# A four-layer decoder on one core: three norms begun inside the stage ahead of them, and layer 3's cross attention ended batch by batch

**Profiler page.** One profiled execution on the slowest core, in us unless ns is written; L12 is line 12 of the kernel. 1 busy time (PEld: TensorE's weight loads), 2 busy tenths in 40 slices (PEclk: granted clock), 3 DMA queues, 4 the chain that ended last, 5 costly groups with the idle time before them and its releaser, 6 DMA issues.

```text
span 1370.0 us, 19005 instructions
## 1 busy us (share of the span) xinstructions
PE 1286.9 (94%) x6986; PEld 717.3 (52%) x7006; DVE 697.7 (51%) x1913; ACT 529.3 (39%) x1228; POOL 259.0 (19%) x338
## 2 busy tenths in 40 slices
PE   7999999958999999999999888999999899889999
PEld 4764444447744444556456644444555477555443
DVE  5744333334556433577567554633567487335433
ACT  3454222224335222256246325433345456234233
POOL 0115000150102200000000102499623423000000
PEclk9999999969979999999999969999889989997999
DMA  7000100100000110100000000010210001000100
GB/s 284 1 1 19 51 23 23 50 1 2 3 0 1 33 33 17 47 1 1 1 1 2 1 1 1 20 42 16 82 43 2 1 1 55 0 0 1 46 31 15
DMA packets 8266, 32.65 MB, mean 24 GB/s; under 512 B 1296, under 2 KB 2416, under 8 KB 7536
## 3 DMA queue, kind: packets, MB, share of 16 engines
q1 hardware_dynamic: 8176, 31.46, 6.4%
HBM read 30.67 MB, written 0.52 MB: 23 GB/s over the span
## 4 chain that ended last, share of the span: by engine, by line
PE 89%; DVE 7%; ACT 2%; issue 1%; POOL 1%; DMA 0%; POOLq 0%; SPq 0%; DVEq 0%; ACTq 0%
PE bank L212 82%; PE bank L621 3%; DVE arena L1230 1%; PE bank L1784 1%; PE bank L648 1%; DVE arena L3286 1%; PE bank L804 0%; PE bank L1093 0%; DVE arena L1933 0%; PE bank L2124 0%; DMA early_params<-in_params_l0a 0%; ACT hidden L2242 0%; PE bank L1816 0%; DVE arena L447 0%; DVE peaks L3275 0%
## 5 line engine op out<-in xcount | busy, mean ns | idle before, releaser
L2701 DVE TENSOR_TENSOR arena<-arena,bank 128x512 f32<-128x512 f32 (+1 forms) x240 | 160.6, 686 | 286.5 <-PE bank L212 168.0
L212 PE MATMUL bank<-arena 128*32 128x16 f32 (+14 forms) x1972 | 251.0, 419 | 23.6 <-DVE arena L1933 4.7
L212 PE MATMUL bank<-h,expert_weights 128*128 128x512 f32 (+1 forms) x536 | 264.5, 599 | 0.0
L212 PE MATMUL bank<-arena,expert_weights 128*128 128x512 f32 (+1 forms) x480 | 237.8, 593 | 0.8
L212 PEld LDWEIGHTS bank<-arena 32*128 32x128 f32 (+5 forms) x1972 | 146.7, 193 | 90.5 <-issue 31.6
L212 PEld LDWEIGHTS bank<-h,expert_weights 128*128 128x128 f32 (+1 forms) x536 | 101.0, 190 | 125.3 <-issue 122.3
L212 PEld LDWEIGHTS bank<-arena,expert_weights 128*128 128x128 f32 (+1 forms) x480 | 91.0, 190 | 109.3 <-issue 95.2
L2590 ACT ACTIVATE arena<-bank 128x512 f32<-128x512 f32 (+1 forms) x112 | 66.8, 597 | 198.1 <-PE bank L212 198.1
L212 PE MATMUL bank<-scaled_h,expert_weights 128*128 128x512 f32 x168 | 85.8, 592 | 0.0
L2590 ACT ACTIVATE arena<-bank,params_l3f 128x512 f32<-128x512 f32 x64 | 44.0, 687 | 71.0 <-PE bank L212 71.0
L2590 ACT ACTIVATE arena<-bank,params_l2f 128x512 f32<-128x512 f32 x64 | 43.5, 687 | 66.1 <-PE bank L212 66.0
(11 more groups left out here) (358 smaller groups left out, 1826.1 us busy)
## 6 DMA issues: line engine op xcount, KB each, us to landing
expert_weights<-in_l0f_experts SPq DMA_DIRECT2D x8, 768.0 KB, 4.4
expert_weights<-in_l1f_experts SPq DMA_DIRECT2D x8, 544.0 KB, 4.0
expert_weights<-in_l2f_experts SPq DMA_DIRECT2D x8, 512.0 KB, 3.5
early_params<-in_dft SPq DMA_DIRECT2D x2, 2048.0 KB, 10.6
expert_weights<-in_l3f_experts SPq DMA_DIRECT2D x8, 512.0 KB, 3.5
early_params<-in_params_l2a SPq DMA_DIRECT2D x1, 2061.5 KB, 10.5
params_l3x<-in_params_l3x SPq DMA_DIRECT2D x1, 1288.5 KB, 13.4
early_params<-in_params_l0x SPq DMA_DIRECT2D x1, 1024.5 KB, 6.9
```

Source lines behind the costliest of these rows:

```text
L212: return self.nc.tensor.matmul(out, lhsT, rhs, start=start, stop=stop, skip_group_check=True)
L2701: v.tensor_tensor(self.slot(k), self.slot(k), other, ALU.mult).then_inc(self.hidden_ready, 1)
```

**Old kernel.**

- median of three runs: 1370.9 us
- the profiled execution's own time: 1371.78 us
- its span in the profile: 1370.0 us, 19005 instructions
- TensorE matmul (PE) busy: 1286.9 us (94%)
- VectorE (DVE) busy: 697.7 us (51%)
- ScalarE (ACT) busy: 529.3 us (39%)
- GpSimd (POOL) busy: 259.0 us (19%)
- chain that ended last: PE 89%, DVE 7%, ACT 2%, issue 1%, POOL 1%
- granted TensorE clock, mean: 0.944 of full speed

**Task.**

```python
x = x + _L2_attn_ref(_layernorm(x), ...)                 # 16 heads of 64, causal
x = x + _L2_xattn_ref(_layernorm(x), ctx_768, ...)       # 16 heads of 8 over 77 context rows
x = x + _L2_ffn_ref(_layernorm(x), ...)                  # 8 experts, top 2
x = x + _L3_attn_ref(_layernorm(x), ...)
x = x + _L3_xattn_ref(_layernorm(x), ctx_768, ...)
x = x + _L3_ffn_ref(_layernorm(x), ...)                  # 8 experts, top 2

def _L2_xattn_ref(x, xf, ...):
    xn, xfn = layer_norm(x, norm_g, norm_b), layer_norm(xf, tnorm_g, tnorm_b)
    q, k, v = xn @ Wq + bq, xfn @ Wk + bk, xfn @ Wv + bv      # 16 heads of 8
    w = softmax(q k / sqrt(8)); return w v

def _L3_xattn_ref(x_text, x_vision, ...):
    ...                                                  # top-32 attention gives c_t
    x = layernorm(x_text, g_norm_in, b_norm_in)
    x = x * (1.0 + mod_gate * scale_in) + mod_gate * shift_in
    y = s4d(x, ...)                                      # a long convolution, by rfft and irfft
    y = y * (1.0 + mod_gate * scale_out) + mod_gate * shift_out
    xt = x_text + y
    h = layernorm(xt, g_ffn, b_ffn)
    xt = xt + (gelu(h @ W1 + b1, approximate=False) @ W2 + b2)
    return layernorm(xt, g_norm_out, b_norm_out)
```

**Modification.** The norm is cut into steps for one batch (`center`, `square`, `take`, `deviate`, `root`, `invert`, `spread`, `scale`), and three places use them. The memory banks of the steps and the places in the arena that would collide are chosen anew; no matmul is added or left out.

In the diff, `heads` is `l2a`'s `SelfHeads`, `begun` is set for `l2f`, and `follows` is `l3x`'s last norm for `l3f`.

```diff
@@ SelfHeads.tensor(self, pe, b, beside=()): l2a, batch 1, is given l2x.first_steps()
+        if beside:
+            beside[0](pe)
         pe.wait_ge(self.rows_ready, self.first_output + (b + 1) * self.outputs)
         for i, weights in enumerate(self.weights):
             last = c.mm(c.bank[7][:, :], weights, self.rows[:, i, :], start=(i == 0), stop=(i == len(self.weights) - 1))
+            if i % 2 == 1 and i + 1 < len(self.weights) and beside:
+                beside[i // 2 + 1](pe)
@@ SelfHeads.vector(self, dve, b, beside=None): l2a, batch 1, is given l2x.first_vector
+        if beside:
+            beside(dve)
         dve.wait_ge(self.projected, self.first_projection + b + 1)
         xb = c.x[:, b * S:(b + 1) * S]
         c.nc.vector.scalar_tensor_tensor(xb, c.bank[7][:, :], self.o_bias, xb, ALU.add, ALU.add).then_inc(c.x_ready, 1)
@@ class NarrowCross
+    def first_steps(self):
+        def center(pe):
...
+            ln.center(pe, norm, 0)
+            context.center(pe)
+        def deviate(pe):
+            ln.deviate(pe, norm, 0)
+            context.means(pe)
+        def spread(pe):
+            ln.spread(pe, norm, 0)
+            context.spread(pe)
+        return center, deviate, spread, self.project_context
+
+    def first_vector(self, dve):
+        ln, norm, context = self.ln, self.norm, self.ctx_norm
+        ln.take(dve, norm, 0)
+        context.take(dve)
+        ln.invert(dve, norm, 0)
+        context.invert(dve)
+        ln.scale(dve, norm, 0)
+        context.scale(dve)
+        self.take_context(dve)
+        self.take_queries(dve, 0)
@@ NarrowCross.tensor
-        pe.wait_ge(*self.q_taken.at(B))
+        pe.wait_ge(*self.q_taken.at(1 if self.heads else B))
         pe.wait_ge(*self.k_ready.at(4))
-        scores(0, 0, 16)
+        if self.heads:
+            scores(0, 0, 3)
+            self.ln.center(pe, self.norm, 1)
+            scores(0, 3, 7)
+            self.ln.deviate(pe, self.norm, 1)
+            scores(0, 7, 11)
+            self.ln.spread(pe, self.norm, 1)
+            scores(0, 11, 16)
+        else:
+            scores(0, 0, 16)
         turn_peaks(0)
         for n in range(self.QUADS):
...
             shifted(n)
+            if self.heads and n == 0:
+                project(1)
+                pe.wait_ge(*self.q_taken.at(B))
...
         weigh(self.QUADS - 1)
+        if self.then_norm:
+            self.ln.center(pe, self.then_norm, 0)
         turn_sums(1, 1)
+        if self.then_norm:
+            self.ln.deviate(pe, self.then_norm, 0)
         spread(1)
@@ Experts.__init__: the order of the first two experts' passes (expert, batch)
+        first = [(e, i) for i in range(B) for e in range(self.EARLY)] if self.begun else []
+        self.passes = first + [(e, i) for e in range(self.EARLY if self.begun else 0, E) for i in range(B)]
@@ Experts.tensor
         turned, first_spread = (7, 9) if self.gated else (11, 13)
+        if self.begun:
+            turned, first_spread = early - 2, early - 1
+        if not self.begun:
+            self.ln.tensor(pe, self.norm)
+            logits(0)
+            logits(1)
+        elif self.follows:
+            logits(0)
+            self.ln.spread(pe, self.follows, 1)
+        else:
+            self.ln.center(pe, self.norm, 1)
+            self.ln.spread(pe, self.norm, 0)
+            self.ln.deviate(pe, self.norm, 1)
+            logits(0)
         for k in range(early):
             upward(k)
+            if self.follows and k == 1:
+                self.ln.center(pe, self.norm, 1)
+            if self.follows and k == 2:
+                self.ln.deviate(pe, self.norm, 1)
+            if self.follows and k == 3:
+                self.ln.spread(pe, self.norm, 1)
+            if self.follows and k == 5:
+                logits(1)
+            if self.begun and not self.follows and k == 0:
+                self.ln.spread(pe, self.norm, 1)
+            if self.begun and not self.follows and k == 1:
+                logits(1)
             if k == turned:
                 turn_gates()
@@ FilmedAttention.tensor (ScalarE and VectorE are put in the same order)
         self.film_in(pe, 1)
+        self.film_out(pe, 0)
+        self.filter_tokens(pe, 0)
         self.turn_tokens(pe, 1)
...
-        self.transform(pe, self.SPECTRUM[1], 1, self.spectrum_ready)
-        self.film_out(pe, 0)
-        self.filter_tokens(pe, 0)
+        self.transform(pe, self.SPECTRUM[1], 1, self.spectrum_ready,
+                       beside=(lambda: ln.center(pe, ffn, 0), lambda: ln.deviate(pe, ffn, 0)))
+        ln.spread(pe, ffn, 0)
         self.film_out(pe, 1)
+        pe.wait_ge(self.out_film_taken, 4)
+        self.widen(pe, 0)
         self.filter_tokens(pe, 1)
-        self.ln.tensor(pe, self.norm_ffn)
...
-        self.ln.tensor(pe, self.norm_out)
+        for m in range(4):
+            self.narrow(pe, 0, m)
+        ln.center(pe, ffn, 1)
+        ln.deviate(pe, ffn, 1)
+        ln.center(pe, out, 0)
+        ln.spread(pe, ffn, 1)
+        ln.deviate(pe, out, 0)
+        self.widen(pe, 1)
+        ln.spread(pe, out, 0)
+        for m in range(3):
+            self.narrow(pe, 1, m)
+        ln.center(pe, then, 0)
+        self.narrow(pe, 1, 3)
+        ln.deviate(pe, then, 0)
+        ln.center(pe, out, 1)
+        ln.spread(pe, then, 0)
+        ln.deviate(pe, out, 1)
```

More of the change, by code:

```diff
@@ L236, in __init__, with use, alternate, half_done @@
         self.out_ready = c.sem("ln_out_ready")
-    def use(self, src, dst, ready, rows=P, chunk=512, gain=None, bias=None, whole=False, twice=False, mask=None):
+    def use(self, src, dst, ready, rows=P, chunk=512, gain=None, bias=None, whole=False, twice=False, mask=None,
+            banks=(0, 1), deviations=(2, 3)):
+        n = 2 * self.uses
         self.uses += 1
-        return dict(n=self.uses - 1, src=src, dst=dst, ready=ready, rows=rows, chunk=chunk, gain=gain, bias=bias,
-                    whole=whole, twice=twice, mask=mask)
+        return dict(n=n // 2, src=src, dst=dst, ready=ready, rows=rows, chunk=chunk, gain=gain, bias=bias,
+                    whole=whole, twice=twice, mask=mask, banks=banks, deviations=deviations, turns=[n, n + 1],
+                    before=[n - 1, n] if n else None)
+    def alternate(self, first, second):
+        n = first["turns"][0]
+        first["turns"], first["before"] = [n, n + 2], [n - 1, n]
+        second["turns"], second["before"] = [n + 1, n + 3], [n + 1, n + 3]
     def done(self, u):
         return self.out_ready, 2 * u["n"] + 2
+    def half_done(self, u, i):
+        return self.out_ready, u["turns"][i] + 1
     def wait_source(self, engine, u, i):
@@ L270, in tensor @@
         for i in range(2):
[L271 to L275, removed]
+            self.deviate(pe, u, i)
         if with_means:
@@ L305, in scalar, with take, invert @@
             with_roots(act)
+    def take(self, dve, u, i):
+        c, k, r = self.c, u["chunk"], u["rows"]
+        self.wait_source(dve, u, i)
+        dve.wait_ge(self.squares_ready, u["turns"][i] + 1)
+        c.nc.vector.tensor_copy(self.centered[0:r, i * k:(i + 1) * k],
+                                c.bank[u["banks"][i]][0:r, 0:k]).then_inc(self.centered_taken, 1)
+    def invert(self, dve, u, i):
+        c = self.c
+        rstd = self.rstd[0:self.width(u), i, 0:self.tiles(u)]
+        dve.wait_ge(self.std_ready, u["turns"][i] + 1)
+        last = c.nc.vector.reciprocal(rstd, rstd)
+        if u["mask"] is not None:
+            c.dve_then(dve, last)
+            last = c.nc.vector.tensor_tensor(rstd, rstd, u["mask"][:, i * TT:(i + 1) * TT], ALU.mult)
+        last.then_inc(self.rstd_ready, 1)
@@ new lines, in scale @@
+    def scale(self, dve, u, i):
+        c, k, r = self.c, u["chunk"], u["rows"]
+        cut = slice(i * k, (i + 1) * k)
+        dve.wait_ge(self.rstd_spread, u["turns"][i] + 1)
+        dve.wait_ge(self.centered_taken, u["turns"][i] + 1)
+        last = c.nc.vector.tensor_tensor(u["dst"][0:r, cut], self.centered[0:r, cut], c.bank[u["banks"][i]][0:r, 0:k],
+                                         ALU.mult)
+        if u["gain"] is not None:
+            c.dve_then(dve, last)
+            last = c.nc.vector.tensor_scalar(u["dst"][0:r, cut], u["dst"][0:r, cut], u["gain"], u["bias"],
+                                             ALU.mult, ALU.add)
+        last.then_inc(self.out_ready, 1)
@@ L307, in vector @@
     def vector(self, dve, u, beside=None, with_scales=None):
-        c, k, r = self.c, u["chunk"], u["rows"]
         for i in range(2):
[L310 to L313, removed]
+            self.take(dve, u, i)
         if beside:
@@ L316, in vector @@
         for i in range(2):
[L317 to L323, removed]
+            self.invert(dve, u, i)
         if with_scales:
@@ L326, in vector @@
         for i in range(2):
[L327 to L336, removed]
+            self.scale(dve, u, i)
 class ContextNorm:
@@ L1744, in wait_taken, with take_queries @@
```

(106 more changed lines are left out.)

275 lines of the change are left out of this document (180 added, 95 removed).

**Effect.** New time over old: 0.989, so faster.

The changed kernel takes 1356.09 us (median of 7 runs, 1355.04 to 1361.71) against 1372.46 us before (7 runs, 1364.93 to 1375.34): a ratio of 0.989, 95% interval 0.9869 to 0.9912, so 12 to 18 us less. The profiled execution took 1355.04 us, its span 1353.2 us.

A forecast was written before the change was run, and what follows sets the result against it. TensorE was taken to bound the kernel, with gains only from filled waits and a higher clock. Layer 2's cross attention (6 + 1 us), its experts (3) and layer 3's end (7 + 4) sum to 21 us: 1350 us, range 1338 to 1362.

The forecast's parts named there:

- its 21 us: Whole forecast gain: 6 us plus 1 us clock in l2x, 3 us in l2f, 7 us plus 4 us clock in l3x.
- Layer 2's cross attention: l2x: scores start 10 us earlier, some 4 us come back among them, leaving 6 us, and 1 us by the clock.
- Layer 2's experts: Around the start of l2f: 3 us gained, where TensorE was counted idle for 3.7 us.
- Layer 3's end: End of l3x into l3f's start: 7 us of 10.4 idle, and 4 us of the 14.5 the clock could give.
- The gates 1 to 2 us late: l3f's start: router hears of batch 1 only after six upward matmuls, so gates may come 1 to 2 us late.
- three transitions: Start of l2x, around l2f's start, end of l3x: TensorE idle 3.7, 3.7 and 10.4 us, 17.8 us in all.
- The strongest way to the other side: Interleaved steps: in-order VectorE and ScalarE queues stall TensorE, keeping its clock low; about 1379 us; chance of slower 0.04.

**Why the prediction was right, and where its sum was off.**

The forecast was 1350 us, with 1338 to 1362; measured were 1356.09 us, a ratio of 0.989. The direction was right and the time lies in the range, but the terms of the sum were not right: it took 16 of its 21 us from waits of TensorE that close and 5 us from a higher clock, and the traces show it the other way round. That the time still lies in the range is in part luck, since errors of both signs met in the sum.

**The main cause.** The change gained mainly because TensorE ran the same matmuls at a higher granted clock around the rearranged norms, and less because it waits less. In the traces layer 2 gave 10.8 us and layer 3's end 12.6 us; of these together 23.3 us (added before rounding), 17.9 are busy time of TensorE and 5.4 idle time. In the code between the two, which the change does not touch, 6.7 us went back at a lower clock, so the span is 16.8 us shorter. Each half of the change, done alone, brings its own stretch to the same time within 0.1 us (216.2 us in layer 2, 201.9 us in layer 3's end) and is worth 0.45% by the times.

- *Layer 2's cross attention: 7 us were forecast, 6.4 measured, but not by the forecast means.* It was said that the scores start 10 us earlier, that 4 us come back among the scores, and that 1 us is the clock's. The scores started 9.0 us earlier relative to l2a's projection (12.1 us behind its start instead of 21.1). But the 6 us without the clock were taken from a start in which the prediction counted 3.7 us of idle time; over the stage, which now also holds the first steps of the experts' norm, TensorE's idle time fell by 2.7 us and its busy time by 3.7, at a clock of 0.88 for 0.81 in the stage's first part and 0.92 for 0.82 in the rest. In the first part the new order is needed: with TensorE's waits filled with unread matmuls in the old order, that part had a higher clock (0.94) than in the changed kernel and still took 32.6 us instead of 28.7. In the rest the filled kernel's clock was lower than before (0.76), and 0.1 us of gain was left over the stage; so how much of the 6.4 us is order and how much is clock stays open.
- *Layer 2's experts: 3 us were forecast, 4.4 measured, up to the norm of layer 3's self attention.* They were put down to waits, and that was wrong: TensorE's idle time there rose, from 3.6 to 4.8 us, and its busy time fell by 5.6 us at a clock of 0.98 for 0.95. With the waits of layer 2 filled in the old order, this part took 151.7 us instead of 154.7. The waits that came are one of 1.00 us for ScalarE, behind table loads of 1.28 us each, and one of 0.81 us for the gates (0.41 before).
- *Layer 3's end: 11 us were forecast, 12.6 measured, but the terms were mis-sized.* It was said that 7 us come from gaps that close and 4 from the clock. TensorE's idle time fell by 3.9 us and its busy time by 8.7. With the old order and five unread matmuls in three of its waits, this part took 204.0 us instead of 214.6, against 201.9 with the new order alone, and the kernel 0.9939 of before, against 0.9954. Filling a wait takes nothing off the path, so most of what the new order brings there is a clock that stays high; beyond that it is worth about 2 us by the traces, and nothing that the times show. The size hangs on the trace of before: in two other traces with the code of this part as before it took 209.7 and 209.3 us, and against these the change gains 7.7 and 7.3 us.
- *The gates 1 to 2 us late:* it was said that the experts' gates come later, as the router hears of batch 1 only behind six upward matmuls. This was right: TensorE waits 0.79 and 0.81 us for them at the start of layer 3's experts, against 0.41 us before.

**The steps that failed** are two. The first is the split of the sum just told: 16 us of closing waits were 5.4, and 5 us of clock were 17.9. The second is what the sum leaves out: it counts a gain at three transitions and puts everything between them at nothing. Layer 3's self attention and the searches of its cross attention took 166.1 us instead of 159.4, for the same instructions, with 1.7 us less idle time and 8.4 us more busy time, at a granted clock of 0.85 for 0.91. The same 166.1 us came with layer 2's early norms alone. With unread matmuls in seven waits of that stretch, it took 159.9 us, and the code behind it was not slower for that. So the 6.7 us are clock; with them the forecast terms of 21 us would have been 14, and without them the measured 23.3 us stand beside the 21. Not all of the 6.7 us need come from the early norms: with layer 3's new end alone, and all work ahead of this stretch as before, it took 162.3 us.

**The strongest way to the other side**, that the fixed order of two batches' steps on VectorE and ScalarE stalls TensorE and keeps its clock low, did not come: in both rearranged stretches of the cross attentions the idle time fell and the clock rose. No row stood behind the 1379 us that it was priced at.

**What stays open** is what lowers the clock. That pauses do it was my theory, and it holds only in part: filling waits brought the clock back in layer 3's end, but with the same matmuls put behind the waits a pause of 2.42 us had a clock of 1.00 behind it, and a shorter one of 2.16 us, 30 us earlier, was followed by a clock of 0.50 (by the times that kernel gained nothing, 0.9999, as the matmuls cost their own time). And code that was not touched had different times: layer 3's end took 214.6, 209.7 and 209.3 us in three traces. No run here separates the share of dense work from the moment at which a pause falls, and none shifted the code in time and changed nothing else. The Trainium skill's page "TensorE: Matmul & The Clock Gate" (Part 1: The HAM clock gate) says that activity releases the clock, and that the number of slow matmuls at a kernel's start differs from run to run. With the first these traces agree as far as one case goes: with the unread matmuls behind the pause of 2.16 us the clock was 0.82 from 4.0 to 6.2 us behind it, and without them 0.50 from 3.9 to 7.6 us. Being busy was not enough everywhere, though: in the kernel before, the profile has TensorE busy without a pause from 1237.1 to 1247.0 us, all at 0.50. The page's second point no run here shows.

**What to carry to other kernels.**

Interleaving a norm with large matmuls can pay in two ways, by the clock and by waits that it takes off the path. Filling the waits with work that nobody reads helps to tell them apart, since what the filler gains is clock. What the filler does not gain is waiting only where the clock also stayed up behind the filled waits: in layer 2's cross attention it rose to 0.94 in the first part and fell to 0.76 in the rest. Where a timeline shows the same matmul at two durations, count the busy time of code that you did not touch as well, since a change can win or lose several microseconds there. A sum made mainly of closed gaps can miss most of what such a stage gives: here 17.9 of 23.3 us were busy time. And one trace of before is not enough to size a gain of this kind, since the same code at layer 3's end took 209 to 215 us.

**What was not expected of the hardware.**

- Code that nobody touched has a few times to choose from: the unchanged stretch took 159.4, 162.3 or 166.1 us in seven traces, each value more than once, each time for the same matmuls and never another one, at a granted clock of 0.91, 0.88 or 0.85. With seven of its short waits filled it took 159.9 us where it had taken 166.1.
- TensorE can be busy without a pause and stay at the lower of its two clocks: in the kernel before it went through the norm and router of layer 3's experts like this from 1237.1 to 1247.0 us, at a granted clock of 0.50 throughout.

```profile
1237.06:1247.00 9.94, 9.94 (x49) 9.94 (x47) 2.42 (x5) 2.41 (x4) 0.00 (x0) 0.50 0.00 0
```

- Useless work can be worth its time: five unread matmuls of 512 columns, 4.3 us at full clock, made the kernel 0.9939 of before (0.9914 to 0.9964) when they stood in waits, and cost nothing that the times show (0.9999, 0.9969 to 1.0028) when they stood behind them.
- Beginning a norm early moves ScalarE's table loads onto the path. From the timeline of ScalarE in the changed kernel, at l2f's start, with what TensorE waited for behind them in the second fence:

```profile
847.26 1.28 ACT L2746 ACT_TABLE_LOAD   x1
848.55 0.26 ACT L2746 ACTIVATE router<-router 128x64 f32<-128x64 f32 x1
848.83 1.28 ACT L2766 ACT_TABLE_LOAD   x1
```

```profile
850.95 6.28 PE L212 MATMUL bank<-h,expert_weights 128*128 128x512 f32 x14 [1.00 <-ACT arena L2773]
```

The exponential of the router stands between two loads of 1.28 us each, in the middle of the experts' activations, and TensorE waits 1.00 us for the next one. In the kernel before, the two loads stood ahead of all these activations, and TensorE went through the upward matmuls of that time without a wait:

```profile
849.27 1.28 ACT L2579 ACT_TABLE_LOAD   x1
855.12 0.26 ACT L2579 ACTIVATE router<-router 128x64 f32<-128x64 f32 x1 [4.57 <-DVE router L2637]
855.40 1.28 ACT L2582 ACT_TABLE_LOAD   x1
```

```profile
854.46 10.55 PE L212 MATMUL bank<-h,expert_weights 128*128 128x512 f32 x24
```
